# Cross-attention block on eight cores: row terms on VectorE, all value products in three passes, a new order of calls

## What was changed

- The row terms leave TensorE. GpSimd adds the high and low part of the key-bias column of M (`columns_w`), TensorE turns it with one transpose (`turn_w`), ScalarE copies the result and issues four DMAs that spread it over the 128 partitions (`spread_w`), and VectorE multiplies each of the four tiles of normalised text by it and sums along the row (`row_term`). TensorE keeps one small product for a constant (`row_constants`).
- `SPLIT_VO` has all eight parts of the value weights. For m = 0 the high parts are made on ScalarE and the low parts on VectorE.
- The contexts are normalised on ScalarE and not on VectorE; GpSimd makes the shift.
- `z1` and `u_prod` get space of their own.
- The loads of the contexts and of the biases move ahead of most of `qk1`. The orders of calls on all four engines are new behind `turn_z1(1)`.

```diff
...
-        u_banks, r_bank = (turn[3], prod[2]), prod[3]
+        u_banks, w_banks, r_bank = (turn[3], prod[2]), (turn[2], prod[3]), prod[3]
...
-        r_rows = probs[0:4, 3, :, :].rearrange("p t s -> p (t s)")
+        w_all = probs[:, 2:4].rearrange("p k t s -> p k (t s)")
...
-        SPLIT_VO = [(1, e) for e in range(EC)]
+        SPLIT_VO = [(m, e) for m in (0, 1) for e in range(EC)]
...
+            load_ctx(1)
             load_qk(1, 0)
+            load_ctx(0)
+            load_biases()
             load_qk(1, 1)
-            load_ctx(0)
             load_qk(1, 2)
             load_qk(1, 3)
-            load_ctx(1)
-            load_biases()
             load_vo(0, 0)
...
-            def row_terms():
-
-                pe.wait_ge(M_lo_done, 2 * DC)
-                pe.wait_ge(query_products, 2 * DC)
-                for c in range(DC):
-                    for h, z in enumerate((z1T_hi, z1T_lo)):
-                        last = mm(r_bank[0:4, :], M[:, :, :, c, BK].rearrange("p h m -> p (h m)"), z[:, c, :],
-                                  c == 0 and h == 0, c == DC - 1 and h == 1)
-                last.then_inc(r_rows_full, 1)
-
-            def row_term_columns():
-
-                pe.wait_ge(r_rows_ready, 1)
+            def turn_w(m):
+
+                pe.wait_ge(w_cols, m + 1)
                 pe.wait_ge(ident_ready, 1)
+                if m == 0:
+                    pe.wait_ge(zx_lo, 2 * DC)
+                else:
+                    pe.wait_ge(M_lo_done, 2 * DC)
+                    pe.wait_ge(query_products, 2 * DC)
+                nc.tensor.transpose(w_banks[m][0:DC, P:2 * P], w_col[:, m, :], ident[:]).then_inc(w_full, 1)
+
+            def row_constants():
+
                 pe.wait_ge(u_sums, 6)
-                for n in range(TILES):
-                    nc.tensor.transpose(r_bank[:, 4 * n:4 * n + 4], r_rows[:, n * P:(n + 1) * P], ident[0:4, 0:4])
-                mm(r_bank[:, 4 * TILES:4 * TILES + 2], ones[:], u_part[:, :, D2], True, True).then_inc(r_full, 1)
+                pe.wait_ge(w_ready, 2)
+                mm(r_bank[:, 0:2], ones[:], u_part[:, :, D2], True, True).then_inc(r_full, 1)
...
-                elif j == 1:
+                elif j == 0:
+                    pe.wait_ge(w_ready, 1)
+                else:
...
             turn_z1(1)
+            joined_weights(1, 2)
+            turn_w(0)
+            key_term(0)
+            joined_weights(1, 3)
+            turn_z2(0)
             project_batch(0, 1)
             project_batch(1, 1)
-            key_term(0)
-            joined_weights(1, 2)
-            turn_z2(0)
             turn_z2(1)
-            joined_weights(1, 3)
+            project(2)
+            project(3)
+            turn_w(1)
+            turn_z2(2)
+            turn_z2(3)
+            key_term(1)
             scores(0)
             scores(1)
-            row_terms()
-            project(2)
-            turn_z2(2)
-            key_term(1)
-            turn_z2(3)
-            row_term_columns()
-            project(3)
+            row_constants()
+            scores(2)
+            scores(3)
             output_weights(0)
-            scores(2)
+            output_weights(1)
             turn_probs(0)
-            scores(3)
-            output_weights(1)
+            output_weights(2)
             turn_probs(1)
-            output_weights(2)
             output_weights(3)
             turn_probs(2)
             context(0)
             context(2)
             turn_probs(3)
             context(1)
+            output(0)
+            constant_row(0)
+            constant_row(1)
             context(3)
-            constant_row(0)
-            output(0)
             output(1)
-            constant_row(1)
+            turn_y(0)
             output(2)
-            turn_y(0)
+            turn_y(1)
             output(3)
-            turn_y(1)
             turn_y(2)
             linear(0)
+            turn_y(3)
             linear(1)
-            turn_y(3)
             linear(2)
             linear(3)
...
+            def norm_ctx(m):
+                act.wait_ge(ctx_shift_done, m + 1)
+                for n in range(TILES):
+                    copy(z2[:, m, n, :], z2[:, m, n, :], scale=ctx_rstd[:, m, n:n + 1],
+                         bias=ctx_shift[:, m, n:n + 1]).then_inc(z2_ready, 1)
...
-            def row_terms():
-                act.wait_ge(r_rows_full, 1)
-                copy(r_rows, r_bank[0:4, :]).then_inc(r_rows_ready, 1)
+            def spread_w(m):
+
+                act.wait_ge(w_full, m + 1)
+                copy(w_row[0:DC, m, :], w_banks[m][0:DC, P:2 * P]).then_inc(w_ready, 1)
+                act.wait_ge(w_ready, m + 1)
+                for c in range(DC):
+                    act.dma_start(w_all[:, m, c * P:(c + 1) * P],
+                                  w_row[c:c + 1, m, :].unsqueeze(1).broadcast_to((1, P, P))).then_inc(w_spread[m], 16)
...
+            norm_ctx(0)
+            spread_w(0)
+            hi_vo(0, 2)
             hi_M(1, 0)
             hi_M(1, 1)
-            bias_product(1, 3)
+            evict_z2(0)
+            hi_vo(1, 0)
             query_product(1, 0)
             hi_M(1, 2)
             hi_M(1, 3)
             query_product(1, 1)
+            evict_z2(1)
             query_product(1, 2)
             query_product(1, 3)
-            row_terms()
-            hi_vo(1, 0)
+            norm_ctx(1)
+            hi_vo(0, 0)
+            evict_t(0)
+            evict_t(1)
+            evict_z2(2)
             hi_vo(1, 1)
-            evict_z2(2)
+            evict_t(2)
+            evict_t(3)
+            evict_z2(3)
+            spread_w(1)
+            hi_vo(0, 1)
+            hi_vo(0, 3)
+            hi_vo(1, 2)
             exp(0)
-            hi_vo(1, 2)
             hi_fc(0)
-            evict_z2(3)
             hi_vo(1, 3)
+            hi_WA(0)
             normalise(0)
+            hi_fc(1)
+            exp(1)
+            hi_fc(2)
+            hi_WA(1)
+            normalise(1)
+            hi_WA(2)
+            exp(2)
             evict_probs(0)
-            hi_fc(1)
-            hi_WA(0)
-            exp(1)
-            normalise(1)
-            exp(2)
-            hi_WA(1)
+            normalise(2)
             exp(3)
-            hi_WA(2)
-            normalise(2)
-            hi_fc(2)
             evict_probs(1)
-            hi_fc(3)
             evict_probs(2)
             hi_WA(3)
             normalise(3)
-            hi_row(0)
+            hi_c(0)
+            hi_c(1)
             hi_row(1)
             evict_probs(3)
-            hi_c(0)
-            hi_c(1)
+            hi_row(0)
             hi_c(2)
             constant_row(0)
+            constant_row(1)
...
-            def norm_ctx(m):
-                dve.wait_ge(ctx_rstd_done, m + 1)
-                for n in range(TILES):
-                    nc.vector.tensor_scalar(z2[:, m, n, :], z2[:, m, n, :], ctx_mv[:, m, n, 0:1],
-                                            ctx_rstd[:, m, n:n + 1], ALU.subtract, ALU.mult).then_inc(z2_ready, 1)
...
-            def row_terms():
+                nc.vector.tensor_scalar(tT[:, k, :], t_banks[k][:], u_col[:, m, j:j + 1], None, ALU.add).then_inc(t_ready[m], 1)
+
+            def row_constants():
                 dve.wait_ge(r_full, 1)
-                nc.vector.tensor_reduce(r_sum[:], r_bank[:, 0:4 * TILES].rearrange("p (n h m) -> p n m h", n=TILES, h=2),
-                                        AX_X, ALU.add).then_inc(r_parts, 1)
-                nc.vector.tensor_scalar(r0[:], r_bank[:, 4 * TILES:4 * TILES + 2], SCALE, None, ALU.mult).then_inc(r_parts, 1)
-                dve.wait_ge(r_parts, 2)
-                for m in (0, 1):
-                    nc.vector.tensor_scalar(r_sb[:, m, :], r_sum[:, :, m], r0[:, m:m + 1], None, ALU.add).then_inc(r_ready, 1)
+                nc.vector.tensor_scalar(r0[:], r_bank[:, 0:2], SCALE, None, ALU.mult).then_inc(r0_ready, 1)
+
+            def row_term(m, n):
+                dve.wait_ge(w_spread[m], 16 * DC)
+                dve.wait_ge(z1_ready, TILES)
+                if m + n:
+                    dve.wait_ge(r_parts, m * TILES + n)
+                nc.vector.scalar_tensor_tensor(r_prod[:], z1[:, n, :], 1.0, w_all[:, m, :], ALU.mult, ALU.mult,
+                                               accum_out=r_sum[:, m, n:n + 1]).then_inc(r_parts, 1)
+
+            def row_terms(m):
+                dve.wait_ge(r0_ready, 1)
+                dve.wait_ge(r_parts, (m + 1) * TILES)
+                nc.vector.tensor_scalar(r_sb[:, m, :], r_sum[:, m, :], r0[:, m:m + 1], None, ALU.add).then_inc(r_ready, 1)
...
+            lo_vo(0, 2)
+            output_row(1, 0)
             lo_M(1, 1)
             lo_M(1, 2)
             lo_M(1, 3)
-            output_row(1, 0)
+            output_row(1, 1)
+            lo_vo(0, 0)
+            row_term(0, 0)
+            key_term(1)
+            output_row(1, 2)
+            row_term(0, 1)
             row_max(0)
-            norm_ctx(1)
```

(135 more changed lines are left out.)

22 lines of the change are left out of this document (9 added, 13 removed).

## The computation

```python
def _ln(x, g, b):
    return (x - mean(x)) * rsqrt(var(x) + 1e-5) * g + b
def _cma(x1, x2, ...):                   # x1: 16 x 256 x 512, x2: 16 x 256 x 256
    x1n, x2n = _ln(x1, ln1_g, ln1_b), _ln(x2, ln2_g, ln2_b)
    q, k, v = x1n @ Wq + bq, x2n @ Wk + bk, x2n @ Wv + bv      # E = 512
    attn = softmax(einsum('bqe,bke->bqk', q, k) * E ** -0.5)
    return einsum('bqk,bke->bqe', attn, v) @ Wo + bo
out_a = _cma(text, audio, ...)
out_v = _cma(text, video, ...)
residual = out_a + out_v + text
return _ln(residual, ln_g, ln_b) @ fc_W + fc_b + residual
```

## Where the time went without the edit

| | before |
|---|---|
| median of 3 runs | 101.2 us (100.89 to 101.44) |
| span of the profiled execution, slowest core | 98.5 us |
| spans of all cores in it | 95.9 to 98.5 us |
| TensorE busy | 91.9 us, 93% |
| VectorE busy | 56.8 us, 58% |
| ScalarE busy | 45.5 us, 46% |
| GpSimd busy | 37.7 us, 38% |
| TensorE busy in each 5 us from 30 to 95 us | 5.00 us |
| moved by the DMA engines, 5 to 30 us | 271 to 362 GB/s in most slices |

### Profiler output for the unedited kernel

The page is one execution under the profiler, slowest core; times in us unless marked ns, Lnnn a source line. Parts: engine busy times, 40 slices in busy tenths (PEclk is TensorE's granted clock), DMA queues, the critical chain, the costliest instruction groups (busy, mean ns, idle before and its releaser), DMA issues.

```text
span 98.5 us, 1392 instructions; the slowest of 8 cores (95.9 to 98.5 us)
## 1 busy us (share of the span) xinstructions
PE 91.9 (93%) x460; PEld 75.2 (76%) x460; DVE 56.8 (58%) x128; ACT 45.5 (46%) x96; POOL 37.7 (38%) x48
## 2 busy tenths in 40 slices
PE   5981999999899999999999999999999999999990
PEld 5951798998799875887478846888888787888880
DVE  1015361993959899489102894994708828640931
ACT  5021263910628962636929865967532325242000
POOL 6003000079850249510892000004572299983000
PEclk9999669999999999999999999999999999999999
DMA  1999999999999500000000000000000000000154
GB/s 19 300 221 306 271 295 362 296 325 314 308 333 313 197 3 0 7 0 0 0 0 0 0 0 0 0 0 0 0 0 7 0 0 0 3 0 0 69 220 144
DMA packets 4477, 10.62 MB, mean 108 GB/s; under 512 B 499, under 2 KB 755, under 8 KB 4470
## 3 DMA queue, kind: packets, MB, share of 16 engines
q1 hardware_dynamic: 4326, 10.51, 33.5%
q10 hardware_dynamic: 144, 0.02, 0.1%
HBM read 9.48 MB, written 1.05 MB: 107 GB/s over the span
## 4 chain that ended last, share of the span: by engine, by line
PE 87%; DMA 8%; DVE 1%; SPq 1%; issue 0%; ACT 0%
PE prod L287 41%; PE turn L287 38%; DMA qk<-in_qk_dram 8%; PE turn L317 2%; PE turn L461 1%; PE prod L370 1%; PE prod L422 1%; PE prod L461 1%; PE turn L422 1%; PE turn L370 1%; DVE z L891 0%; DVE z1T L734 0%; SPq L231 0%; ACT z1T L545 0%; SPq L228 0%
## 5 line engine op out<-in xcount | busy, mean ns | idle before, releaser
L287 PE MATMUL prod<-qk 128*128 128x258 f32 x64 | 16.1, 401 | 2.5 <-DMA qk<-in_qk_dram 2.5
L287 PEld LDWEIGHTS prod<-qk 128*128 128x128 f32 x64 | 12.2, 199 | 4.6 <-DMA qk<-in_qk_dram 2.9
L287 PE MATMUL turn<-z1T,M 128*128 128x256 f32 (+1 forms) x72 | 12.4, 325 | 0.4 <-DVE z1T L734 0.4
L287 PEld LDWEIGHTS turn<-z1T,M 128*128 128x128 f32 x72 | 10.4, 188 | 1.9 <-issue 0.6
L997 POOL TENSOR_TENSOR vo_lo<-vo,vo_hi 128x770 fp32r<-128x770 f32 x4 | 7.2, 1824 | 5.8 <-ACT vo_hi L545 5.8
L1000 POOL TENSOR_TENSOR u_prod<-u_prod 128x514 f32<-128x514 f32 x6 | 7.0, 1160 | 6.0 <-ACT u_prod L545 5.7
L734 DVE TENSOR_TENSOR z1T<-turn,z1T 128x256 fp32r<-128x256 f32 (+1 forms) x10 | 4.5, 473 | 5.9 <-ACT z1T L545 5.9
L545 ACT ACTIVATE u_prod<-qk 128x257 f32<-128x257 f32 x8 | 4.0, 511 | 7.8 <-DMA qk<-in_qk_dram 7.1
L287 PE MATMUL turn<-vo 128*128 128x512 f32 x16 | 7.2, 591 | 0.0
L997 POOL TENSOR_TENSOR row_parts<-c_row,row_parts 128x512 fp32r<-128x512 f32 x1 | 1.3, 1270 | 15.3 <-ACT row_parts L545 15.3
L545 ACT ACTIVATE z1T<-turn 128x256 fp32r<-128x256 f32 (+1 forms) x10 | 3.9, 429 | 6.2 <-PE turn L317 6.1
(11 more groups left out here) (129 smaller groups left out, 203.9 us busy)
## 6 DMA issues: line engine op xcount, KB each, us to landing
qk<-in_qk_dram SPq DMA_DIRECT2D x8, 385.0 KB, 10.1
vo<-in_vo_dram SPq DMA_DIRECT2D x4, 770.0 KB, 17.0
x_in<-in_x_dram SPq DMA_DIRECT2D x2, 512.0 KB, 8.1
fcW<-in_L_xattn_fc_W_dram SPq DMA_DIRECT2D x1, 1024.0 KB, 18.7
out_dram<-z SPq DMA_DIRECT2D x3, 256.0 KB, 3.3
z<-in_ctx_dram SPq DMA_DIRECT2D x1, 512.0 KB, 12.4
z<-in_fside_BxSxS_dram SPq DMA_DIRECT2D x1, 512.0 KB, 14.2
out_dram<-z SPq DMA_DIRECT2D x2, 128.0 KB, 1.9
```

Of the source, the lines that this page charges most:

```text
L287: return nc.tensor.matmul(out, l, r, start=start, stop=stop)
```

## Expected

The prediction took TensorE to bound the kernel, with 87% of the chain of waits. From 101.2 us it took off 3.4 us of TensorE work and added 0.5 us of new gaps, giving 98.3 us, range 97.2 to 99.9 us.

## On the chip

Run time went down by 1.0%.

| | before | after |
|---|---|---|
| median of 4 runs | 101.3 us (100.9 to 102.6) | 100.1 us (99.4 to 104.2) |
| ratio of after to before | | 0.990, 95% interval 0.986 to 0.994 |
| span of the profiled execution, slowest core | 98.5 us | 98.1 us |
| spans of the cores at a mean clock of 0.995 or more | 95.9 to 96.7 us, median 96.6 | 95.9 us (two cores) |
| TensorE, VectorE, ScalarE, GpSimd busy | 91.9, 56.8, 45.5, 37.7 us | 90.4, 62.9, 52.3, 39.8 us |

The change made the kernel faster by 1.0%. The forecast of 98.3 us asked for 3%, and the measured time lies outside its range.

A forecast was written before the change was run, and what follows sets the result against it.

The forecast's parts named there:

- 0.5 us of new gaps: Allowance for TensorE idling around 60 to 66 us, where exponential, inverse, normalisation, turned probabilities and contexts stand close together.
- What leaves TensorE: Row-term products (2.06 us) and fp32 value product of m = 0 (1.3 us saved) leave: 3.4 us, all on the path.
- The added work lies elsewhere: Row multiplications put 6.2 us on VectorE, high parts 3.2 us on ScalarE; with low parts VectorE gets some 10 us more.
- TensorE reads qk1 late enough: qk1 parts loading behind the contexts come at most 1.05 MB, 3.4 us, later; TensorE was claimed to read them late enough.
- Room on VectorE: VectorE and ScalarE, busy 46 to 58% of the span, have room on average for the added work, but not everywhere.
- The route to the other side: Late m = 1 row terms idle TensorE over 4 us before turned probabilities, ending about 102 us; slower by over 0.5%: 0.06.

## Looking back

### Why the prediction was right in direction and wrong in size

The forecast was 98.3 us (range 97.2 to 99.9 us) from 101.2 us: 3.4 us less work on TensorE and 0.5 us of new gaps. Measured were 100.1 us, 1.0% less than before. The work did leave; on a core at full clock (core 3) 2.3 us of it came back behind the start of the first projection, as four stops of 1.84 us in all and a slower start behind each, and 0.4 us as a stop ahead of it. The main cause of the four stops is that ScalarE, which makes operands for TensorE, is held while it issues the DMAs that spread the key column.

- **What leaves TensorE: right.** The forecast took 2.06 us for the eight row-term products and 1.3 us for the fp32 value product, 3.4 us in all. From the first projection to the first product of the contexts TensorE needed 45.9 us before. With three quarters of the spread of the key column left out and all else kept, it needed 42.5 us on four of eight cores, 3.4 us less, with 0.4 us of stops in it as before. In the changed kernel itself it needed 44.8 us on core 3.
- **"The added work lies elsewhere", with 0.5 us of new gaps around 60 to 66 us: the step that failed.** It priced the new copies and multiplications and left out the issue of the eight DMAs that spread the key column. ScalarE issues them, four at a time, and is held for 3.07 us and 3.99 us (core 3); its high parts of the value weights and of M stand behind them. The gaps came earlier than forecast, on core 3 at 31 to 33 us (0.30 and 0.45 us), 48 us (0.85 us) and 53 us (0.24 us). This is the main cause: with two of the eight DMAs issued and VectorE's work kept, the kernel took 96.9 us at best and 94.5 us of span at full clock, against 99.0 and 96.0 us with all eight, on the same chip. In the changed kernel it is the issue and not the landing of the data: VectorE waits for the spread once, for 0.3 to 0.6 us at 53 to 56 us, and all the stops come ahead of that. The landing is the limit next to it: with the issue moved to SyncE the data landed behind the loads, TensorE had a stop of 2.1 to 2.7 us on seven cores, and the kernel took 101.4 us at best. What the shorter hold alone would bring, with the data landing as they did, no run shows. In the stop of 0.45 us VectorE's own longer list has a share: a low part of the value weights stands between two low parts of M.
- **"TensorE reads qk1 late enough", with these loads now behind the contexts: right on seven cores, and it left ScalarE out.** On the eighth, TensorE waited 0.29 us and ScalarE twice, 0.77 and 0.78 us, as ScalarE's products with qk1 had been moved ahead of its copies of x. That was the slowest core (98.1 us), which took 47.4 us from the first projection to the first product of the contexts. When the changed kernel ran again on another chip, the three slowest cores (97.3, 98.8 and 99.2 us) were again those on which ScalarE waited twice. No run took this order back, so its share in the time of the slowest core is not shown.
- **The order of VectorE's calls in the first stage: not read.** The statistics of the second half of x had been moved ahead of the low parts of M. They wait for a load, and TensorE waits 0.3 to 1.1 us ahead of the first projection on seven of eight cores in the profiled execution. Putting the call back did not bring this time back: it put a stop of 0.8 to 1.7 us on the low parts of x, and the kernel took 102.5 us at best, where the kernel before took 98.9 us on that chip.
- **Room on VectorE, read from busy shares: too simple.** VectorE was busy for 58% before and 64% after. But a row multiplication of 0.69 us took 2.31 us where it began 0.09 us behind a GpSimd instruction of 1.85 us; where it began 0.05 us ahead of it, it kept 0.69 us and the GpSimd instruction took 2.31 us. With three quarters of the spread left out, a stop of 0.6 to 1.0 us was left on the four cores where GpSimd began first. The Trainium skill, "SBUF — State Buffer", section "Who interferes with whom", says that a VectorE instruction with two SBUF inputs contends with a GpSimd instruction that reads SBUF, over an exclusive lock; these rows agree.
- **The route to the other side: it did not come.** The row terms of m = 1 did not hold the turned probabilities for 4 us; the loading of these probabilities into TensorE waited 0.3 to 0.7 us in the changed kernel, and TensorE's products no more than 0.3 us in either of its profiled executions.
- **The three passes for m = 0 brought nothing that can be seen here.** With them taken back to fp32 alone, the span at full clock was 96.0 us, as with them, though on another chip. The 1.3 us on TensorE were right; the stop for their parts (0.76 to 1.09 us, with a slower start behind it) is of the same size. Where three quarters of the spread were left out, four cores had the whole 3.4 us, this saving in it.

The Trainium skill, "DMA: Bandwidth & Descriptors", section "Issuing engines are not separate DMA queues", calls the time on the issuing engine usually small relative to the DMA itself. On core 3 it is smaller here too, 0.48 to 2.06 us for one DMA against landings of 4.4 to 10.4 us, but it lay on the path: 7.1 us of hold in all. About 1.5 us of that would have been waited in any case: with one DMA in place of the first four, ScalarE still stood for 1.3 to 1.5 us, until TensorE's product or a load was there.

The time is that of the slowest core, and so it depends on the clock as well. On a second chip the changed kernel gained 0.4 us of span at full clock (96.4 to 96.0 us) and nothing in its fastest execution (99.0 against 98.8 us). So the 1.0% is shown for one chip only, and how much of the difference is the clock is not settled.

### What to carry to other kernels

In these runs a DMA in ScalarE's list took ScalarE's time like any other instruction (0.48 to 2.06 us each on core 3): where a computing engine issues a DMA, count the issue as a term of its own, look at what stands behind it in that list, and ask what moving it to another queue puts it behind. On an engine that bounds the kernel, removed work is worth its time only up to the next operand that others must bring; look for that operand engine by engine, in the order of their lists, and not by busy share. A call moved in a list of a helping engine shifts everything behind it, so that undoing one move alone can be worse than the change. The core that sets the time may have a wait of its own, so read the slowest core as well as a typical one.

### What the runs showed of the hardware

- Four DMAs that each copy 512 bytes to 128 partitions out of one took ScalarE 2.92 us and 3.84 us to issue (0.48 us the shortest, 2.06 us the longest) and landed 4.4 to 10.4 us after issue (core 3 of the changed kernel). The shortest and the longest are of the same form.
- A VectorE instruction on four columns took 1.79 us instead of 0.22 us beside a GpSimd instruction of 1.95 us, and both ended at 45.9 to 46.0 us.
- TensorE was granted less than full clock while it was busy. Core 0 of the changed kernel, whose last stops were 1.96 us at 9 us and 0.31 us at 16 us (columns: window, length, busy us and instructions of PE, PEld, DVE, ACT, POOL, then granted clock, DMA share, GB/s), and core 3 in the same execution:

```profile
25.00:30.00 5.00, 5.00 (x29) 4.34 (x29) 3.57 (x5) 2.14 (x6) 0.73 (x1) 0.81 0.97 324
30.00:35.00 5.00, 5.00 (x31) 4.61 (x30) 4.47 (x7) 5.00 (x13) 2.42 (x2) 0.81 0.99 233
```

```profile
25.00:30.00 5.00, 5.00 (x37) 4.69 (x36) 3.08 (x5) 1.93 (x6) 0.55 (x1) 1.00 0.97 320
```

A mean of 0.81 lies between the two levels of 1.2 and 2.4 GHz, nearer the higher; core 0 shows it in every 2 us stretch from 24 to 38 us. Six of eight cores had it between 20 and 40 us in that execution, always both of a pair (0 and 1, 4 and 5, 6 and 7) while cores 2 and 3 kept 1.00, and none of the cores of the kernel before. Eight joined-weight products took 2.12 us on core 0 and 1.75 us on core 3. The same kernel on the other chip did not show it there, so it is not shown to be the change's doing.
